# Convolution block on eight cores: other channel tiles get the tap additions made by DMA

### What does this kernel compute?

```python
# x: (2, 384, 256, 256) f32; w_in (384, 384), w_dw (384, 1, 3, 3), w_out (384, 192)
t  = einsum('bchw,oc->bohw', group_norm(x, 32 groups), w_in)
tf = rfft2 of the 8 x 8 patches of t;  tf *= fft_filter;  t = irfft2(tf)
t  = depthwise 3 x 3 convolution of t with w_dw, padding SAME
x1, x2 = t[:, :192], t[:, 192:]
return x + einsum('bchw,oc->bohw', gelu(x1) * x2, w_out)
```

### What was edited?

`DMA_TAPS` lists the DMA additions by channel tile, as (row, column) offsets. The five of a window go from two, two and one (tiles 0, 1, 2) to none, three and two. VectorE's taps go from seven, six and seven to nine, five and six. GpSimd now issues all five additions, with the first residual load behind the third as before, and then the second and the third residual load.

```diff
-DMA_TAPS = (((0, 1), (0, -1)), ((0, 1), (0, -1)), ((0, 1),))
+DMA_TAPS = ((), ((0, 1), (0, -1), (1, 0)), ((0, 1), (0, -1)))
...
             for S in range(NW + 1):
                 last = sum(len(t) for t in DMA_TAPS) - 1
-                for n in range(last):
+                for n in range(last + 1):
                     add_tap(S, n)
                     if n == last // 2:
                         add_x(S - 1, 0)
                 add_x(S - 1, 1)
-                add_tap(S, last)
                 add_x(S - 1, 2)
```

### What does the profiler show before the change?

One profiled execution on the slowest core, in us unless ns is written; L12 is line 12 of the kernel. 1 busy time (PEld: TensorE's weight loads), 2 busy tenths in 40 slices (PEclk: granted clock), 3 DMA queues, 4 the chain that ended last, 5 costly groups with the idle time before them and its releaser, 6 DMA issues.

```text
span 1010.0 us, 10185 instructions; the slowest of 8 cores (1000.4 to 1010.0 us)
## 1 busy us (share of the span) xinstructions
PE 667.6 (66%) x3796; PEld 573.8 (57%) x3796; DVE 778.9 (77%) x840; ACT 428.8 (42%) x735; POOL 87.9 (9%) x94
## 2 busy tenths in 40 slices
PE   0000000000202999999989989989989989999998
PEld 0000000000102999999889879779779879888445
DVE  3778988888777177888779869778777787797776
ACT  0000000000100456568558658659658658666243
POOL 0000000000000000011311210210210210200001
PEclk9999999999999999999989989989999998998998
DMA  9999999999995111357998877887797696693378
GB/s 258 342 346 337 333 347 347 341 336 344 340 322 180 43 53 71 57 105 140 150 181 162 195 202 189 161 238 189 144 260 188 124 280 178 120 232 84 83 206 226
DMA packets 56740, 212.96 MB, mean 211 GB/s; under 512 B 27300, under 2 KB 29300, under 8 KB 36212
## 3 DMA queue, kind: packets, MB, share of 16 engines
q1 hardware_dynamic: 37732, 157.46, 46.5%
q0 software_dynamic: 18960, 54.86, 29.8%
HBM read 155.68 MB, written 25.17 MB: 179 GB/s over the span
## 4 chain that ended last, share of the span: by engine, by line
DMA 44%; PE 40%; DVE 7%; ACT 3%; POOL 3%; issue 2%; SPq 1%; POOLq 0%; DVEq 0%; ACTq 0%
DMA t_buf<-in_x_all 25%; DMA acc<-tmp 18%; PE ps L568 6%; PE ps L633 6%; PE ps L596 5%; DVE y L988 5%; PE ps L597 5%; PE ps L598 5%; PE ps L683 3%; PE ps L668 2%; POOL pool_s L523 2%; PE ps L664 2%; PE ps L581 1%; ACT tmp L839 1%; PE ps L665 1%
## 5 line engine op out<-in xcount | busy, mean ns | idle before, releaser
L1065 DVE SCALAR_TENSOR_TENSOR acc<-t_buf,taps,acc 128x2048 f32<-128x2048 f32 (+4 forms) x218 | 372.7, 1719 | 34.2 <-DMA acc<-tmp 31.8
L568 PE MATMUL ps<-dft_s,xt 128*128 128x128 f32 x870 | 132.0, 291 | 254.3 <-DMA xt<-in_x_px 249.4
L988 DVE BATCH_NORM_STATS2 y<-t_buf 128x6 f32<-128x512 f32 x384 | 236.8, 681 | 56.6 <-DMA t_buf<-in_x_all 55.9
L568 PEld LDWEIGHTS ps<-dft_s,xt 128*128 128x128 f32 x870 | 121.5, 202 | 261.3 <-DMA xt<-in_x_px 250.6
L723 ACT ACTIVATE bx_hi<-ps 128x384 fp32r<-128x384 f32 x145 | 71.0, 489 | 278.4 <-PE ps L568 277.1
L596 PE MATMUL ps<-wi_hi,bx_hi 128*128 128x384 f32 x435 | 162.4, 373 | 3.2 <-DVE tf L1041 1.5
L597 PE MATMUL ps<-wi_lo,bx_hi 128*128 128x384 f32 x435 | 149.4, 344 | 0.0
L598 PE MATMUL ps<-wi_hi,bx_lo 128*128 128x384 f32 x435 | 149.2, 343 | 0.0
L1041 DVE TENSOR_TENSOR tf<-ps,fil 128x384 f32<-128x384 f32 x145 | 80.0, 552 | 54.5 <-PE ps L598 54.0
L633 PE MATMUL ps<-dftt_s,tf 128*128 128x128 f32 (+1 forms) x816 | 96.4, 274 | 0.7 <-DVE tf L1041 0.7
L633 PEld LDWEIGHTS ps<-dftt_s,tf 128*128 128x128 f32 x816 | 95.7, 192 | 1.1 <-DVE tf L1041 1.1
(11 more groups left out here) (74 smaller groups left out, 625.8 us busy)
## 6 DMA issues: line engine op xcount, KB each, us to landing
t_buf<-in_x_all SPq DMA_DIRECT2D x94, 1024.0 KB, 16.0
acc<-tmp POOLq DMA_DIRECT2D x30, 1024.0 KB, 8.6
xt<-in_x_px SPq DMA_DIRECT2D x25, 768.0 KB, 7.5
y<-in_x_own POOLq DMA_DIRECT2D x17, 1024.0 KB, 12.5
out<-y SPq DMA_DIRECT2D x17, 1024.0 KB, 7.3
xt<-in_x_px SPq DMA_DIRECT2D x9, 960.0 KB, 9.3
t_buf<-in_x_all SPq DMA_DIRECT2D x8, 256.0 KB, 16.0
out<-y SPq DMA_DIRECT2D x4, 512.0 KB, 4.9
```

The lines of the kernel that those rows point to most:

```text
L568: mm = nc.tensor.matmul(dft_bank(n)[:, k * P:(k + 1) * P], xt[:, g % XRING, q, k * P:(k + 1) * P], dft_s[:], start=(k == 0), stop=(k == KT ...
L988: ins = nc.vector.bn_stats(bnst[:, at:at + 6], ring[:, n % RING, i * BN:(i + 1) * BN])
L1065: nc.vector.scalar_tensor_tensor(dst, src, weight, dst, ALU.mult, ALU.add).then_inc(tap[k], 1)
```

### What were the times without the change?

| | |
|---|---|
| time, median of 2 runs | 1014.75 us (1014.0 to 1015.5) |
| the profiled execution: time, span of its slowest core | 1011.77 us, 1010.0 us |
| spans of the eight cores | 1000.4 to 1010.0 us |
| busy over the span: PE, DVE, ACT, POOL | 66%, 77%, 42%, 9% |
| chain that ended last: DMA, PE, DVE, ACT | 44%, 40%, 7%, 3% |
| of it `t_buf<-in_x_all` (statistics), `acc<-tmp` (tap additions) | 25%, 18% |
| tap additions `acc<-tmp`: count, KB each, median us to landing | 30, 1024.0, 8.6 |
| residual loads `y<-in_x_own`: count, KB each, median us to landing | 17, 1024.0, 12.5 |

### What did the forecast say?

TensorE nearly sets the pace (72.74 of 77 us), but VectorE's tile-1 wait stops it: 15.5 us less 4.3 us given back is 11.2 us a window, 67 us in six; 1014.75 + 67 = 1082 us, range 1052 to 1106.

### Did it help?

New time over old: 1.083, so slower.

The changed kernel takes 1100.39 us (median of 11 runs), 1.083 times the kernel before (95% interval 1.078 to 1.088): slower by about 84 us at the 1014.75 us of before (1014.75 x 0.083). In some executions one die runs slower than the other, and the ratios leave these out. In the profiled execution all eight cores are longer: 1079.9 to 1102.3 us, at a mean granted TensorE clock of 0.921 (the slowest core) to 0.958, where it was 0.972 to 0.982. The profiled execution took 1104.12 us; its slowest core is core 1, where it was core 4 before.

The account below looks back on a forecast made before the run.

Parts of the forecast that it names:

- The chain on tile 1 makes the tap 15.5 us late: VectorE's first tile-1 tap, slot 651.14, waits until 666.6 for three chained additions, each link about 1.5 us GpSimd plus 7.6 landing.
- The wait on tile 2 is up to 4.5 us and is swallowed by the later one: VectorE's first tile-2 tap, slot from 632.55, waits for a second addition landing at 637; the longer tile-1 wait covers this.
- The freed gelu of tile 0 and TensorE's slack give back 4.3 us a window: Tile 0's gelu waits for no DMA, its product loses a 3.8 us wait; at most TensorE's 4.3 us slack returns.
- The residual load behind the last addition costs nothing on the path: Moving the second residual load behind the last tap addition keeps that addition near 7.6 us, at no cost on the path.
- The strongest way to end not slower: The three links run early enough, tile 0's wait is gone, windows fall to TensorE's 72.74 us: 989 us; faster 0.03.
- its undisturbed 7.6 us: Time from issue to landing assumed for a tap addition, kept near this for the last one by moving the residual load.
- three additions on one tile cost by their number: Follow-up rival: tile 1's three additions cost whenever they start, ratio 1.07 to 1.09 with one, three and two's alternative one, three, one; no chance given.

### Why was the prediction right in its mechanism, and a term of its sum was off?

The forecast was 1082 us (1052 to 1106), with slower at 0.90; measured were 1100.39 us, 1.083 of the kernel before.

The main cause is that the new distribution gives tile 1 three DMA additions, each issued only when the one before it has landed. VectorE's first tap on tile 1 waits for the third, and since the filter products stand behind it in VectorE's order, TensorE waits too. In the profiled window (the strip of rows on which the taps are summed) VectorE stands still for 14.09 us there (17.33 us on another core), and TensorE's waits for the filter product over the windows are 58.7 us. Shown by shortening this wait and changing nothing else: with that tap two places later in VectorE's order, and all DMAs untouched, the kernel took 1039.29 us, 1.019 of the kernel before. On one core, the same in both, the six waits on tile 1 fell from 102.5 to 51.2 us and the span by 47.3 us, while the waits on tile 2 stayed (24.6 and 27.1 us).

- *The chain on tile 1 makes the tap 15.5 us late.* Right, with the size. From a window's first addition to this tap were 48.0 us after (643.21 to 691.24), and 31.5 us to the same slot before (619.64 to 651.14): 16.5 us. Links were estimated at 8.7 to 9.1 us and measured at 9.0, 9.4 and 10.6. Here two misses nearly cancel: GpSimd's part of a link was 1.0 and 0.1 us and not 1.5, and the additions landed after 8.0, 9.2 and 10.6 us and not after 7.6.
- *The wait on tile 2 is up to 4.5 us and is swallowed by the later one.* Too small, but right in the consequence. In the profiled window it was 8.16 us on the slowest core and 4.74 on another, and over all windows and cores 3.8 to 8.2. There the second addition on tile 2 waited for the first to land, and was issued 12.5 us after it on the slowest core; before, on two tiles, 9.8. The chain on tile 1 did not start later for it: 19.0 us after the window's first addition, 20.0 before. And with one addition moved from tile 1 to tile 0, a 7.24 us wait on tile 2 stayed while the kernel came down to 1.019.
- *The freed gelu of tile 0 and TensorE's slack give back 4.3 us a window; net 11.2 us, in six windows 67 us.* This holds for the time that TensorE stands still. What was off is a term that the sum put at nothing: it took TensorE's own work as fixed, and that work became longer.

Busy time of the same 3774 matmuls from 300 us on: core 1 before and after, then core 2 before and after (PE is the first figure behind the comma):

```profile
300.00:1140.00 840.00, 654.84 (x3774) 564.14 (x3774) 546.31 (x471) 423.56 (x728) 88.01 (x90) 0.98 0.56 134
300.00:1140.00 840.00, 692.50 (x3774) 600.44 (x3774) 542.11 (x464) 428.99 (x728) 84.02 (x90) 0.90 0.58 134
```

```profile
300.00:1140.00 840.00, 655.09 (x3774) 564.11 (x3774) 545.49 (x468) 422.92 (x728) 89.32 (x90) 0.97 0.56 134
300.00:1140.00 840.00, 665.31 (x3774) 574.54 (x3774) 542.47 (x466) 426.88 (x728) 78.02 (x90) 0.94 0.56 134
```

Core 1 is busy for 37.7 us more, core 2 for 10.2 us more, and the other six lie between, 21.8 us in the mean. The spans grew by 76.9 us (core 2) to 101.9 us (core 1). Take the longer busy time off, and 63 to 70 us are left on every one of the eight cores: these are the 67 us of the forecast. So the 18 us between 1082 and 1100.39 lie in TensorE's longer work.

In the profiled window it shows behind the stall. From the late tap to the next window's first addition were 46.7 us before (651.14 to 697.84). Core 2 of the changed kernel needs 41.8 us (691.12 to 732.92), which is the give-back as forecast, and a window of 89.1 us, 10.9 above the 78.2 of before. Core 1, the slowest, needs 48.4 us (691.24 to 739.60): nothing is given back, and a window is 95.3 us. Busy time in stretches behind the stall, core 1, then core 2 of the changed kernel:

```profile
695.00:710.00 15.00, 12.14 (x70) 11.93 (x69) 11.80 (x8) 7.19 (x13) 0.00 (x0) 0.77 0.43 138
710.00:735.00 25.00, 25.00 (x130) 21.94 (x130) 17.88 (x13) 16.34 (x25) 0.86 (x1) 0.80 0.41 94
```

```profile
695.00:710.00 15.00, 12.59 (x82) 12.40 (x81) 13.05 (x10) 8.21 (x16) 0.00 (x0) 0.90 0.39 137
710.00:735.00 25.00, 25.00 (x153) 22.20 (x152) 21.05 (x15) 20.06 (x30) 1.94 (x3) 1.00 0.53 148
```

In 25 us without an idle moment core 1 does 130 matmuls at 0.80, core 2 153 at 1.00. The rows show two kinds of low clock. One stands at the stalls on all eight cores: 0.50 to 0.81 from 690 to 695 us, and still 0.80 on core 1 from 695 to 700 us, where it is busy again. The other is a stretch at 0.81 on cores 0 and 1 alone, from 702 to 861 us but for the time around their stalls; both cores enter and leave it together, and the other six have none. All eight cores have the stalls, so this second kind is not explained by a core's own waits. It is also not needed for the time: core 4, which has none of it, is busy for 21.1 us more than before and took 1097.5 us.

- *The residual load behind the last addition costs nothing on the path.* Right in sign, and worth more than was said: the changed kernel with that load put back ahead of the fifth addition is at 1.117 in place of 1.083, and the new queue order alone, with the old distribution, takes the kernel to 993.73 us, 0.974. So the change joins a gain of 26 us (0.026 x 1014.75) to a distribution of taps that costs about 110 us beside it (1.083 less 0.974). That the last addition would keep its undisturbed 7.6 us did not come true: it took 10.6 us in the profiled window, with the load issued 4.75 us behind it.
- *The strongest way to end not slower: windows fall to TensorE's 72.74 us, 989 us.* That place exists, though not by this change: with the queue order alone a window was 72.9 us and the kernel took 993.73 us.

One rival was that three additions on one tile cost by their number. With one addition moved from tile 2 to tile 0, tile 1 kept its three but they began one place earlier, and the kernel took 1047.71 us (1.026): it is the landing of the last one against its slot that costs.

The Trainium skill, TensorE: Matmul & The Clock Gate, section on the HAM clock gate, says that the clock gate follows how busy the array has recently been and that an idle array is given half the clock. The trace agrees: on core 1 of the changed kernel TensorE was busy for 0.79 us of the stretch from 690 to 695 us, at a granted clock of 0.52.

```profile
685.00:690.00 5.00, 2.71 (x19) 2.52 (x18) 0.00 (x0) 1.86 (x5) 0.86 (x1) 1.00 1.07 236
690.00:695.00 5.00, 0.79 (x3) 0.82 (x4) 3.76 (x3) 0.00 (x0) 0.00 (x0) 0.52 1.00 208
695.00:700.00 5.00, 5.00 (x28) 5.00 (x27) 5.00 (x4) 0.00 (x0) 0.00 (x0) 0.80 0.69 216
```

What stays open: why cores 0 and 1 stay at 0.81 through fully busy stretches, and the other six don't. No run held the waits and varied the clock, so that the longer work follows from the waits is not shown. The seven kernels speak for it in part. TensorE's busy time for the same matmuls was, over the cores, 643 to 647 us with the queue order alone (993.73 us), 654 to 660 before, 658 to 662 with the tap placed later (1039.29 us), 661 to 666 with one addition moved from tile 1 to tile 0 (1039.06 us), 664 to 674 with one moved from tile 2 to tile 0 (1047.71 us) and 665 to 693 in the changed kernel. But with the load put back ahead, where VectorE's wait at that tap is longest (25.61 us in one window), it was 666 to 679, so the length of the waits alone does not set it.

### What carries over to other kernels?

Additions that must follow one another into one tile are a chain: count the links, multiply by issue-to-landing, and place the first instruction that waits for the last link no earlier than it lands, above all on an engine whose later work others wait for. Here two places in VectorE's order were worth about 60 us, and one load moved behind the window's last addition was worth 26 to 39 us. A sum of stalls is not the whole cost: TensorE's work beside them grew too, by 10 to 38 us a core. A change of two parts should be split before it is judged: one half was a gain, the other cost four times as much.

### What did the runs show of the hardware?

- With a load of 1 MB issued 1.57 us ahead of a 1 MB tap addition on the same queue, the addition took 17.7 us to land (the load put back ahead of it); in the changed kernel, with the load 4.75 us behind it, 10.6 us; and with the queue order alone, the load 0.58 us behind it, 9.4 us.
- A granted clock of 0.81, neither of the two levels of 1.2 and 2.4 GHz (0.5 and 1.0), held on cores 0 and 1 of one die through 40 fully busy us (715 to 755 us of the changed kernel, 210 matmuls on each), while cores 2 and 3 of that die were at 1.00 (249 and 233 matmuls). The mean time of a mixing matmul (L596) over 600 to 960 us was 374 ns on core 1 and 350 ns on core 2.
